# Spreading one batch's second-layer steps over more matmul groups, and splitting the other batch's block sums

## The diff under test

In the groups, VectorE's two scans (`before`, `after`) leave `block_maxima` and get a step of their own, so that k = 2 has the scans, k = 3 the joins, k = 4 the negative maxima, and k = 5 and 6 one half of `spread_out` each; the two `spread_maxima` and their copies and `prob_args` go from k = 5 and 6 to k = 6 and 7. In group `L1_AT`, `add_acc(1, ...)` stands ahead of `second_up`. In the tail, the block sums of batch 1 are made in two parts, blocks 0 to 2 ahead of batch 0's third pair and blocks 3 to 7 behind it, and ScalarE's `copy_sum(1)` stands behind the second half of the carries.

```diff
@@ steps of VectorE, batch 0
-        dve_steps(0, *BLOCKS, *JOINS, *CARRIED, *MAXIMA, "parg0", "parg1", *EDIAG)
+        dve_steps(0, *BLOCKS, *CARRIED, *JOINS, *MAXIMA[:4], "parg0", "neg1", "parg1", *EDIAG)
@@ ScalarE
-                elif k in (5, 6):
-                    copy_max(k - 5)
+                elif k in (6, 7):
+                    copy_max(k - 6)
...
             exp_carry(1, halves[0])
             round_carry(1, 0)
-            copy_sum(1)
             exp_carry(1, halves[1])
             round_carry(1, 1)
+            copy_sum(1)
@@ VectorE, block_maxima
+
+            def maxima_beside(b):
+
                 step_done("before", b, nc.vector.tensor_tensor_scan(
...
@@ VectorE, second_layer and second_layer_bank
                     block_maxima(0)
                 elif k == 2:
+                    maxima_beside(0)
+                elif k == 3:
                     max_joins(0)
-                elif k == 3:
+                elif k == 4:
                     negative_maxima(0)
-                elif k == 4:
-                    for n in range(NT):
-                        spread_out(0, n)
+                elif k in (5, 6):
+                    spread_out(0, k - 5)
...
-                elif k in (5, 6):
-                    prob_args(0, k - 5)
+                elif k in (6, 7):
+                    prob_args(0, k - 6)
@@ VectorE, the groups
+                if i == L1_AT:
+
+                    add_acc(1, i - LAG - 1)
                 second_up(i)
...
-                if i > LAG and groups[i - LAG - 1][3]:
+                if i > LAG and groups[i - LAG - 1][3] and i != L1_AT:
                     add_acc(1, i - LAG - 1)
@@ TensorE, the groups
-                          L1_AT + 5: ((dve_l1, DVE_L1["parg0", 0]), None),
-                          L1_AT + 6: ((dve_l1, DVE_L1["parg1", 0]), None)}
+                          L1_AT + 6: ((dve_l1, DVE_L1["parg0", 0]), None),
+                          L1_AT + 7: ((dve_l1, DVE_L1["parg1", 0]), None)}
...
-                if k in range(7):
+                if k in range(8) and k != 5:
                     pe.wait_ge(gate1_done, L1_AT + k + 1)
...
-                elif k in (5, 6):
-                    spread_maxima(0, k - 5)
+                elif k in (6, 7):
+                    spread_maxima(0, k - 6)
@@ TensorE, the tail
-            for j in range(4, NJ, HEAD):
-                pool_probs(0, range(j, j + HEAD))
-                pool_carries(0, range(j, j + HEAD))
-                if j == 4:
-                    block_sums(1, range(NJ))
+
+            block_sums(1, range(3))
+            pool_probs(0, range(4, 6))
+            pool_carries(0, range(4, 6))
+            block_sums(1, range(3, NJ))
+            pool_probs(0, range(6, NJ))
+            pool_carries(0, range(6, NJ))
```

More of the change, by code:

```diff
@@ L1116, in _ @@
             block_maxima(1)
+            maxima_beside(1)
             max_joins(1)
```

## The program it belongs to

```python
g = einsum('bsd,edf->ebsf', h, Wg); u = einsum('bsd,edf->ebsf', h, Wu)
expert_outs = einsum('ebsf,efd->ebsd', silu(g) * u, Wd)
expert_output = einsum('be,ebsd->bsd', gating_probs, expert_outs)
shared = (silu(h @ Sg) * (h @ Su)) @ Sd
x = x + (1 - sg) * expert_output + sg * shared
...
attn_in = tanh(einsum('bsd,da->bsa', x, W1) + b1)
scores = einsum('bsa,a->bs', attn_in, v)
# by prompt type: l <= j, l >= j, or l != j
p = softmax(where(mask, scores[:, None, :], -1e30), axis=-1)
pooled = einsum('bjl,bld->bjd', p, x) / cnt[..., None]
x = x + pooled
```

## The kernel as it stood

| what | value |
|---|---|
| time, median of 3 runs | 1134.2 us (1134.17 to 1134.56) |
| the profiled execution's own time | 1133.94 us |
| its span | 1132.2 us |
| TensorE busy | 1123.4 us, 99% |
| VectorE busy | 794.8 us, 70% |
| ScalarE busy | 651.7 us, 58% |
| GpSimd busy | 274.8 us, 24% |
| granted TensorE clock | 1.00 of full speed |
| TensorE busy from 1102.8 us to the end (29.4 us) | 25.15 us |

### One profiled run, no edit

How to read it: one execution, slowest core, us unless ns; L and a number is a source line. 1 busy time by engine, 2 the same in 40 slices (tenths; PEclk the granted TensorE clock), 3 DMA queues, 4 the chain that set the end, 5 groups by cost and what they waited for, 6 DMA issues and landing times.

```text
span 1132.2 us, 14899 instructions
## 1 busy us (share of the span) xinstructions
PE 1123.4 (99%) x4955; PEld 921.9 (81%) x4955; DVE 794.8 (70%) x1165; ACT 651.7 (58%) x1170; POOL 274.8 (24%) x368
## 2 busy tenths in 40 slices
PE   8999999999999999999999999999999999999998
PEld 6788888888888888888888888888888888887786
DVE  7977776767777776666766777776767677666755
ACT  7756555555555555555555555555555566555664
POOL 7612612132231202021211111111212133301201
PEclk9999999999999999999999999999999999999999
DMA  5200100000000000000000000000000011000002
GB/s 161 76 10 29 56 29 15 15 28 29 29 28 29 29 29 28 29 28 28 29 28 29 28 29 23 12 22 29 29 28 29 28 56 55 30 1 29 1 1 75
DMA packets 38637, 36.70 MB, mean 32 GB/s; under 512 B 3232, under 2 KB 38560, under 8 KB 38560
## 3 DMA queue, kind: packets, MB, share of 16 engines
q1 hardware_dynamic: 37744, 35.21, 9.8%
q10 hardware_dynamic: 816, 0.52, 0.2%
HBM read 33.63 MB, written 2.10 MB: 32 GB/s over the span
## 4 chain that ended last, share of the span: by engine, by line
PE 95%; DVE 1%; issue 0%; ACT 0%; DVEq 0%; ACTq 0%
PE acc_of L1150 11%; PE acc_of L1152 11%; PE acc_of L1151 11%; PE v_both L1150 8%; PE v_both L1152 8%; PE v_both L1151 8%; PE e_ps L1152 6%; PE e_ps L1150 6%; PE e_ps L1151 6%; PE g_ps L1150 6%; PE g_ps L1152 6%; PE g_ps L1151 6%; PE e_ps L1225 1%; DVE x_nat L1062 0%; PE v_both L1276 0%; PE g_ps L1276 0%
## 5 line engine op out<-in xcount | busy, mean ns | idle before, releaser
L1150 PE MATMUL acc_of<-h_hi,wd_hi 128*128 128x512 f32 x576 | 225.4, 391 | 0.0
L1152 PE MATMUL acc_of<-h_lo,wd_hi 128*128 128x512 f32 x576 | 224.2, 389 | 0.0
L1151 PE MATMUL acc_of<-h_hi,wd_lo 128*128 128x512 f32 x576 | 224.1, 389 | 0.0
L652 ACT ACTIVATE silu<-g_ps 128x512 f32<-128x512 f32 x144 | 86.2, 598 | 224.2 <-PE g_ps L1152 224.2
L646 ACT ACTIVATE v_both<-g_ps 128x512 f32<-128x512 f32 x144 | 83.8, 582 | 188.8 <-PE g_ps L1152 187.4
L919 DVE TENSOR_TENSOR gate<-e_ps,v_part 128x512 f32<-128x512 f32 x144 | 99.4, 690 | 119.0 <-PE e_ps L1152 118.9
L939 DVE SCALAR_TENSOR_TENSOR v_both<-silu,gates,v_both 128x512 f32<-128x512 f32 x144 | 108.6, 754 | 93.5 <-PE v_both L1152 92.1
L1150 PE MATMUL v_both<-xs_hi,wq_hi 128*128 128x512 f32 x432 | 168.5, 390 | 0.7 <-DVE up L924 0.5
L1152 PE MATMUL v_both<-xs_lo,wq_hi 128*128 128x512 f32 x432 | 168.1, 389 | 0.0
L1151 PE MATMUL v_both<-xs_hi,wq_lo 128*128 128x512 f32 x432 | 168.1, 389 | 0.0
L475 POOL TENSOR_TENSOR wd_hi<-raw_d,zero 128x256 fp32r<-128x256 f32 x80 | 55.9, 698 | 424.1 <-PE acc_of L1152 422.0
(11 more groups left out here) (191 smaller groups left out, 1902.4 us busy)
## 6 DMA issues: line engine op xcount, KB each, us to landing
raw_d<-in_L_cond_Wd SPq DMA_DIRECT2D x35, 256.0 KB, 3.7
raw<-in_L_cond_Wg SPq DMA_DIRECT2D x34, 256.0 KB, 2.6
raw<-in_L_cond_Wu SPq DMA_DIRECT2D x34, 256.0 KB, 3.1
out_x<-x_nat SPq DMA_DIRECT2D x8, 256.0 KB, 2.1
x_nat<-in_x SPq DMA_DIRECT2D x7, 256.0 KB, 5.3
raw<-in_L_cond_Sg SPq DMA_DIRECT2D x5, 256.0 KB, 2.6
raw<-in_L_cond_Su SPq DMA_DIRECT2D x5, 256.0 KB, 3.0
raw_d<-in_L_cond_Sd SPq DMA_DIRECT2D x5, 256.0 KB, 3.7
```

What stands on the lines that cost most here:

```text
L652: nc.scalar.activation(silu0[:, i % 2, :], g_ps[:], ACT.Silu).then_inc(silu0_done, 1)
L1150: nc.tensor.matmul(ps, w_hi, a_hi, start=start, stop=False, skip_group_check=True)
L1151: nc.tensor.matmul(ps, w_lo, a_hi, start=False, stop=False, skip_group_check=True)
L1152: return nc.tensor.matmul(ps, w_hi, a_lo, start=False, stop=stop, skip_group_check=True)
```

## A guess before measuring

The prediction took TensorE to bound the groups, with VectorE costing time only where TensorE waits. Gains of 1.1 us in the groups and 0.9 us in the tail summed to 2.0 us, giving 1132.1 us, range 1131.2 to 1133.2 us.

## On the chip

The kernel needs nearly the same time, 0.18% less.

| | before | changed |
|---|---|---|
| time, median of 20 runs each | 1134.27 us | 1132.23 us |
| range of the runs | 1133.98 to 1134.56 | 1131.98 to 1132.62 |
| ratio, with its 95% interval | | 0.9982 [0.9976, 0.9988] |
| span of the profiled execution | 1132.2 us | 1130.3 us |
| TensorE busy | 1123.4 us | 1122.3 us |

The account below looks back on a forecast made before the run.

Parts of the forecast that it names:

- The attention product: In group k = 0, its second half waits 0.4 us for add_acc; put ahead of second_up, add_acc ends about 0.7 us sooner.
- The transposes of group k = 2: They wait for a gate behind two VectorE scans; with the scans a group later it is in time: 0.5 to 0.7 us.
- The halves of spread_out: In the groups, halving this VectorE step takes off perhaps another 0.1 us.
- That VectorE had 0.6 us or more idle ahead of each gate, so that the moved steps cost nothing: In their new groups, scans, joins and halves find VectorE idle 0.6 us or more before the gate and should cost nothing.
- The tail: Three block sums fill TensorE's 0.7 us idle behind the carries and the late pair's staggered start goes: 0.9 us.
- What sets the end: In the tail, VectorE's chain of finishing pairs sets the end and starts 0.9 us sooner.
- The way in which it would have ended slower: Long VectorE steps beside GpSimd make gates k = 3 and 4 0.8 us late; rest_sum delays tail blocks: 1135.0 us, chance 0.04.

## Afterwards

### Why the prediction was right, and where its terms were not

The main cause of the 2.04 us is that TensorE, which bounds the kernel, no longer waits for VectorE in places of the last ten groups and of the tail behind them. By the trace 1.37 us came in the groups and 0.68 us in the tail. The prediction was 2.0 us, made up of 1.1 in the groups and 0.9 in the tail. The groups gave 0.27 us more and the tail 0.22 us less, and that these cancelled is luck: the sum hit closer than its terms.

- **The attention product** (first of the ten groups, k = 0) was said to wait 0.4 us for VectorE's reading of an accumulator, `add_acc`, and to stop waiting once that reading came ahead of `second_up`. With this one step put back the kernel took 1132.76 us against 1132.23, and the groups' stretch was 0.55 us longer. The mechanism was right and the term 0.15 us short. Before, the second half started 0.42 us later than without a wait (its row has 0.26 us of that in brackets, the rest is lost overlap), and its first instruction took 0.11 us longer. The reading was forecast to end 0.7 us sooner; measured from the start of the gate it ended 1.36 us sooner (3.25 us behind it before, 1.89 us now), since it also fills the 0.68 us for which VectorE had waited for TensorE ahead of `up`.
- **The transposes of group k = 2** were said to lose 0.5 to 0.7 us to a gate that stood behind two scans on VectorE. With the scans put back the kernel took 1132.94 us; the transposes waited 0.46 us for the gate again, and 0.67 us were lost in all. Right.
- **The halves of spread_out**, one step of VectorE dealt out over two groups, were put at 0.1 us. They were not run alone. What is left of the groups' gain is 1.37 - 0.55 - 0.67 = 0.15 us. The traces have 0.10 us of it: before, the first `spread_maxima` on TensorE began 0.42 us behind the product ahead of it (1063.29 to 1063.71 us) and the second 0.32 us; in the changed kernel both begin 0.32 us behind. That the halving did this is argued, not shown by a run of its own.
- **That VectorE had 0.6 us or more idle ahead of each gate, so that the moved steps cost nothing**, held in its outcome only. The idle time left ahead of the gates of k = 3 to 7 was 0.76, 0.61, 0, 0.32 and 0.32 us. At k = 5 the negative maxima stood beside GpSimd's work and used up all of it (the last of them took 0.62 us where the like step took 0.28 in the tail), and the gate began 0.21 us late. TensorE did not wait all the same: the gate ended at 1062.13 us, and the place in the group where a step on TensorE would stand came at 1062.39 us. A gate has some slack there, 0.48 us at k = 2 in the changed kernel (1036.98 to 1037.46 us), and the prediction did not count it.
- **The tail** is the term that was wrong in size: 0.9 us were forecast and 0.68 came. It was put together from 0.7 us of idle TensorE ahead of batch 0's third pair, on the ground that the carries ahead of it were issued in about 0.25 us, and from a pair that started staggered and took 1.14 us where others take 0.9. Both steps failed. The carries hold TensorE for 0.43 us before the next product can start, so the pair was late by 1.01 - 0.43 = 0.58 us and not by 0.7. And there was no stagger: the pair's instructions followed each other 0.22 us apart with the wait and without it. Only the first was longer, 0.49 us against 0.38; the rest of the 1.14 us against 0.87 is overlap with the row ahead, which the 0.58 us hold already. So 0.58 + 0.11 = 0.69 us. With the tail's part of the change alone the tail was 0.69 us shorter and the groups unchanged (1133.60 us against 1134.19).
- **What sets the end** was named rightly: VectorE's chain of finishing pairs of blocks, 1.18 us a pair, moved whole. With all eight of batch 1's block sums ahead of the third pair that chain started 0.64 us later than in the changed kernel (1132.80 us), so filling TensorE's gap alone is not enough: the filler must be short enough that VectorE isn't left idle behind it. With three blocks it was idle for 0.52 us there, with eight for 2.70 us.
- **The way in which it would have ended slower**, with VectorE's moved scans and joins at their long durations beside GpSimd and the rest of batch 1's sum holding up the last pair, did not come about. The scans ran at 0.41 and 0.40 us and the second join at 0.35 us, so the gates of k = 3 and 4 were in time, and the rest of the sum was through 0.27 us before the fourth pair was ready on TensorE. For the second scan that was close: it began 0.11 us ahead of an operation of 1.38 us on GpSimd. Before, the join that began 0.10 us behind this same operation took 1.34 us. Nothing in the prediction decides which of the two comes first.
- **ScalarE's copy of the sum behind the second carries** was not in the prediction's sum. Put back alone it left the time at 1132.18 us, although the carries came 2.4 us later: it is worth nothing here.

The prediction gave a gain of over 0.2% a chance of 0.41 and one within 0.2% a chance of 0.55, as its forecast lay next to that bound; 0.18% was measured.

### What to carry to other kernels

When one engine is busy for 99% of the span, look at the few rows of it that have any idle time in brackets, and at what the engine named there did just before: here two such rows in the groups and a third in the tail, at 0.26, 0.44 and 0.42 us, led to 1.9 of 2.04 us. On TensorE such a wait costs more than its bracket: undoing it gave 0.55, 0.67 and 0.69 us. Size it from start to start, by comparing with the same rows where nothing waits, and do not add a long row on top of idle time that was counted from the issue of the row ahead. A filler for a gap must be short enough that the engine that comes next is fed as well.

### What was seen of the hardware

A step of VectorE that began while GpSimd was in an operation took up to four times as long as without it. The same scan took 0.88 us before, where it began 0.19 us behind `wd_lo` on GpSimd (1036.78 to 1037.58 us), and 0.40 us a group later; the second join took 1.34 us where GpSimd had started 0.1 us ahead of it, and 0.35 us with GpSimd idle, in the changed kernel. The rows are those of the join before and in the changed kernel, and then those of the changed kernel's second scan:

```profile
1044.79 1.29 POOL L464 TENSOR_TENSOR raw<-raw 128x512 f32<-128x512 f32 x1 [7.21 <-DMA raw<-in_L_cond_Su]
1044.89 1.34 DVE L990 SCALAR_TENSOR_TENSOR row_after<-row_after,f_after,row_self 128x128 f32<-128x128 f32 x1
```

```profile
1052.29 0.35 DVE L993 SCALAR_TENSOR_TENSOR row_after<-row_after,f_after,row_self 128x128 f32<-128x128 f32 x1
```

```profile
1043.58 0.40 DVE L980 TENSOR_TENSOR_SCAN row_after<-row 128x127 f32<-128x127 f32 x1
1043.69 1.38 POOL L464 TENSOR_TENSOR raw<-raw 128x512 f32<-128x512 f32 x1 [6.60 <-DMA raw<-in_L_cond_Su]
```

The join began 0.10 us after GpSimd's operation and ended 0.15 us after it, so it looks held, not slowed. The scan that began 0.11 us ahead of that operation kept its 0.40 us. The Trainium skill, page "SBUF — State Buffer", section "SBUF: two separate sides", says that the two engines share a port pair as an exclusive lock, which a VectorE operation with two SBUF inputs needs against a GpSimd operation that reads SBUF, and that whichever starts first keeps it for the whole instruction. VectorE's rows agree with it: the one that came second was held, the one that came first was not. GpSimd's operation, which came second to the scan by 0.11 us, took only 0.09 us longer than before (1.38 against 1.29 us), though the scan had 0.29 us left to run; spans on GpSimd are rough. So the length of a step moved on VectorE depends on what GpSimd does at its new place, and on which of the two starts first. In this change the second join moved away from GpSimd's operation, the second scan came just ahead of one and no longer just behind one, and the negative maxima moved behind the start of one. A long step costs time only if the gate behind it is late enough: the join's 1.34 us before did not hold TensorE, whose product behind that gate started 0.32 us behind the one ahead of it, against 0.31 us in the changed kernel.
